# The last stage of a four-layer graph network, written out in ten steps over two buffers, with the normalisation on the scalar engine

## The chip, the core and the metric

The kernel runs on one core of a Trainium2 chip. Its engines work side by side and meet at semaphores: PE (TensorE, matmuls and transposes), DVE (VectorE), ACT (ScalarE), POOL (GpSimd) and SP (SyncE, which here only issues DMAs). The metric is the device time of one execution in microseconds (us), lower is better; the median of several runs is compared.

## What is computed

Four graph layers over 6250 nodes with 96 features and 206250 edges, each followed by a residual and a layer norm. The first three are an attention, a mean aggregation with batch norm, and a pair of graph convolutions. The change concerns the end of the fourth:

```python
def _L3_gnn_ref(x, edge_index, edge_attr, W1, b1, W2, b2):
    src, dst = edge_index[0], edge_index[1]
    msg = jax.nn.relu(x[src] + edge_attr)
    aggr = jax.ops.segment_sum(msg, dst, num_segments=x.shape[0])
    h = x + aggr
    h = jax.nn.relu(h @ W1 + b1) @ W2 + b2
    return x + jax.nn.relu(h)
...
x = _layernorm(x + _L3_gnn_ref(x, edge_index, edge_attr_96, L3_gnn_W1, L3_gnn_b1, L3_gnn_W2, L3_gnn_b2), axis=-1)
```

`_layernorm` subtracts a row's mean and divides by the root of its variance plus 1e-5. The stage in question therefore computes the layer norm of 2x + relu(relu((x + aggr) W1 + b1) W2 + b2) for each node.

## The kernel before

The program runs in stages, each a block with one instruction stream for every engine and a barrier at either end: `setup`, `edge_keys`, `group_starts`, `project`, the attention pass, then (for these inputs) `node_layers`, which does layers two and three with dense matmuls, then the edge pass of the fourth layer (`edge_pass` with kind "relu"), and last `after_edges`, which the change rewrites.

`after_edges` finds `c.x_nodes` (node features, 125 nodes on the partitions, 50 tiles of 96) and `c.sums` (the aggregate, features on the partitions, one column for a node) in SBUF. It works in ten steps (`STEPS`) of five tiles (`ST`), 625 nodes each (`SN`). Columns are cut into `PIECES` of 500 and 125, since 625 fp32 do not fit into one bank of PSUM. `steps` writes the first step out and runs the other nine in a hardware loop (`Fori`).

In a step, ACT copies the five tiles of x to `xs` (L1606); PE transposes them into `ps_t` (L1586); DVE adds the aggregate and writes `st` (L1623); PE multiplies by W1 into `ps_h` (L1591); ACT adds b1, rectifies and writes `hid` (L1609), whose last row of ones carries b2; PE multiplies by W2 back into node order, `ps_n` (L1597); DVE computes max(`ps_n`, 0) + `xs` and adds `xs` once more (L1626, L1628); `layer_norm` takes the statistics per tile (L1059, L1063), waits for ACT's root (L1075), inverts it (L1066) and normalises tile by tile into `rows` (L1068). SP stores `rows` to the output (L1097).

Every buffer exists once. ACT's copy of the next step waits for `rows_ready` of this one, as `xs` is read to the end; the order on each engine is the order of the code, and the waits are on semaphores that count steps. `Chain` makes DVE wait for its own earlier operation where one reads what the other wrote.

The class `Count`, which the new code uses, does the same as `Chain` for written-out code; `node_layers` uses it already. `node_layers` also does its layer norms in ten written-out steps over two buffers, with the normalisation as five `Identity` activations on ACT (L1955) and the shift, minus mean times inverse root, on DVE (L2096).

Of the kernel before, what the change touches and what calls it, by code (L numbers as in the profile page):

```python
# [15 lines left out]
ALU = mybir.AluOpType  # L16
ACT = mybir.ActivationFunctionType
AX_X = mybir.AxisListType.X
F32 = mybir.dt.float32
# [89 lines left out]
def sbuf(nc, name, shape, dt):  # L109

    return nc.sbuf_tensor(f"{name}_{nc.next_id()}", shape, dt)
# [1447 lines left out]

def after_edges(nc, c, out):  # L1560

    with ExitStack() as ctx:
        s = semaphores(nc, ctx, ["x_copied", "turned", "s_ready", "h_done", "h_ready", "out_done", "var_ready", "taken", "root_ready",
                           "rows_ready", "stored", "chain", "ones_made"], "mlp")
        xs = ctx.enter_context(sbuf(nc, "xs", [TN, ST, D], F32))
        st = ctx.enter_context(sbuf(nc, "st", [D, SN], F32))
        hid = ctx.enter_context(sbuf(nc, "hid", [D + 1, SN], F32))
        h = ctx.enter_context(sbuf(nc, "h", [TN, ST, D], F32))
        rows = ctx.enter_context(sbuf(nc, "rows", [TN, ST, D], F32))
        ps_t = ctx.enter_context(psum(nc, "ps_t", [P, 1024], F32))  # L1570
        ps_h = ctx.enter_context(psum(nc, "ps_h", [P, 1024], F32))
        ps_n = ctx.enter_context(psum(nc, "ps_n", [P, ST, D], F32))
        n = Norm(nc, ctx)
        with nc.Block() as block:
            @block.sync
            def _(sp):
                store_steps(sp, s, out, rows[:, :, :])

            @block.tensor
            def _(pe):  # L1580
                def turn(t):
                    pe.wait_ge(s["x_copied"], t + 1)
                    wait(pe, s["s_ready"], t)
                    for k in range(ST):
                        q = psum_tile_at(k)
                        ins = pe.transpose(ps_t[0:D, q:q + TN], xs[:, k, :], c.ident[0:TN, 0:TN])  # L1586
                    ins.then_inc(s["turned"], 1)
                    pe.wait_ge(s["s_ready"], t + 1)
                    wait(pe, s["h_ready"], t)
                    for a, q, w in PIECES:  # L1590
                        ins = pe.matmul(ps_h[0:D, q:q + w], c.w_1[:, :], st[:, a:a + w], start=True, stop=True)  # L1591
                    ins.then_inc(s["h_done"], 1)
                    pe.wait_ge(s["h_ready"], t + 1)
                    pe.wait_ge(s["ones_made"], 1)
                    wait(pe, s["rows_ready"], t)
                    for k in range(ST):
                        ins = pe.matmul(ps_n[0:TN, k, :], hid[:, k * TN:(k + 1) * TN], c.w_2[:, :], start=True, stop=True)  # L1597
                    ins.then_inc(s["out_done"], 1)

                steps(pe, turn)  # L1600

            @block.scalar
            def _(act):
                def turn(t):
                    wait(act, s["rows_ready"], t)
                    act.activation(xs[:, :, :], c.x_nodes[:, ds(t * ST, ST), :], ACT.Copy).then_inc(s["x_copied"], 1)  # L1606
                    act.wait_ge(s["h_done"], t + 1)
                    for a, q, w in PIECES:
                        ins = act.activation(hid[0:D, a:a + w], ps_h[0:D, q:q + w], ACT.Relu, bias=c.b_1[:, 0:1])  # L1609
                    ins.then_inc(s["h_ready"], 1)  # L1610
                    root_of_var(act, c, s, t, n)

                steps(act, turn)

            @block.vector
            def _(dve):
                dve.memset(hid[D:D + 1, :], 1.0).then_inc(s["ones_made"], 1)
                def turn(t):
                    ch = Chain(dve, s["chain"], t, 4)
                    dve.wait_ge(s["turned"], t + 1)  # L1620
                    wait(dve, s["h_done"], t)
                    for a, q, w in PIECES:
                        ins = dve.tensor_tensor(st[:, a:a + w], c.sums[0:D, ds(t * SN + a, w)], ps_t[0:D, q:q + w], ALU.add)  # L1623
                    ins.then_inc(s["s_ready"], 1)
                    dve.wait_ge(s["out_done"], t + 1)
                    ch.then(dve.scalar_tensor_tensor(out=h[:, :, :], in0=ps_n[0:TN, :, :], scalar=0.0, in1=xs[:, :, :],  # L1626
                                                     op0=ALU.max, op1=ALU.add))
                    ch.then(dve.tensor_tensor(h[:, :, :], h[:, :, :], xs[:, :, :], ALU.add))  # L1628
                    wait(dve, s["stored"], t * 16)
                    layer_norm(dve, ch, c, s, t, n, h, rows).then_inc(s["rows_ready"], 1)  # L1630

                steps(dve, turn)
        clear_semaphores(nc, s)


# [706 lines left out]
```

## Time and profile before

| | |
|---|---|
| median of 3 runs | 5845.55 us (5843.9 to 5848.97) |
| the profiled execution's own time | 5837.06 us |
| its span (first to last event on the core) | 5835.3 us |
| PE busy | 3271.9 us (56%) |
| POOL busy | 3210.1 us (55%) |
| DVE busy | 2293.0 us (39%) |
| ACT busy | 968.2 us (17%) |
| DMA queues, mean over the span | 111 GB/s |

The profile is one execution recorded by the chip. Busy times are sums over the whole program; what an engine waits for is read stage by stage. The last of 40 slices of the span, some 146 us, holds the last stage: there POOL is at 0 tenths, PE at 4 and DVE at 3. The stage's window, from the last edge sum at about 5688.7 to the end, is the subject of the rows further down. The page's chain of waits, followed back from the last instruction, names the operations of this stage one after another, each engine in turn.

### The profile page before, as it was taken

How to read it: one execution, taken by the hardware profiler on the slowest of the kernel's cores; microseconds unless marked ns; L12 is line 12 of the kernel's file. 1: busy time of each engine (PE TensorE's matmuls, PEld its weight loads, DVE VectorE, ACT ScalarE, POOL GpSimd, SP SyncE). 2: the span in 40 equal slices, each digit the busy share in tenths (PEclk: the TensorE clock that was granted, in tenths of full speed). 3: DMA queues.
4: the chain of work that ended last, by engine and by line, in shares of the span. 5: the costliest groups of instructions: out<-in, count | busy, mean ns of one | idle time of the engine just before them, and what ended most of it. 6: DMA issues, size and time to landing. Idle time of an engine off the chain costs nothing. (4 is left out here: it accounts for less than half of the span.)

```text
span 5835.3 us, 79505 instructions
## 1 busy us (share of the span) xinstructions
PE 3271.9 (56%) x22508; PEld 3092.7 (53%) x22508; DVE 2293.0 (39%) x3944; ACT 968.2 (17%) x2461; POOL 3210.1 (55%) x3299
## 2 busy tenths in 40 slices
PE   0257777777777777599699995222222222222224
PEld 0157766677767767499699995222222222222222
DVE  3267777787778777600311111111111111111113
ACT  0112222222222222311422121000000000000001
POOL 1067777777777777400100002777777777777770
PEclk9666777666677767599799997555555555555555
DMA  6256666666666666322122332333333333333320
GB/s 79 79 124 163 165 169 160 162 166 170 161 162 166 168 169 161 98 110 117 62 115 110 118 119 74 78 78 76 76 77 76 79 77 76 77 77 77 79 68 17
DMA packets 593573, 646.59 MB, mean 111 GB/s; under 512 B 405750, under 2 KB 444149, under 8 KB 593171
## 3 DMA queue, kind: packets, MB, share of 16 engines
q1 hardware_dynamic: 462547, 399.34, 24.4%
q0 software_dynamic: 130720, 243.74, 17.7%
q8 instruction: 123, 2.02, 0.2%
q14 instruction: 183, 1.50, 0.1%
HBM read 588.36 MB, written 54.36 MB: 110 GB/s over the span
## 5 line engine op out<-in xcount | busy, mean ns | idle before, releaser
L987 POOL DMA_INDIRECT got<-node_table,idx x1616 | 1560.7, 966 | 1228.5 <-DMA idx<-src_in 712.0
L693 POOL DMA_INDIRECT spare<-kv_table,idx x1616 | 1582.3, 979 | 493.3 <-issue 489.4
L1004 PE MATMUL ps_seg<-onehot,msg 128*96 128x42 f32 x3232 | 557.3, 365 | 1550.5 <-ACT msg L1015 1550.5
L1004 PEld LDWEIGHTS ps_seg<-onehot,msg 128*96 128x96 f32 x3232 | 532.4, 277 | 1575.4 <-issue 1575.4
L731 PE MATMUL ps_e<-w_e,local_t 97*128 97x96 f32 x3232 | 614.7, 369 | 489.1 <-DVE key_edge L848 364.8
L1042 DVE TENSOR_TENSOR total<-got,attr 128x768 f32<-128x768 f32 x202 | 195.8, 969 | 1751.1 <-DMA got<-node_table,idx 1751.1
L731 PEld LDWEIGHTS ps_e<-w_e,local_t 97*128 97x128 f32 x3232 | 577.0, 276 | 504.0 <-issue 429.0
L1834 PE MATMUL node_ps<-spare,half_strips 125*125 125x288 bf16 x5000 | 636.1, 287 | 10.2 <-POOL spare L1788 10.2
L1834 PEld LDWEIGHTS node_ps<-spare,half_strips 125*125 125x125 fp8e4 x5000 | 617.3, 137 | 13.8 <-issue 10.4
L720 PE MATMUL ps_pair<-spare,local_t 128*125 128x250 bf16 x2500 | 519.4, 364 | 34.8 <-ACT strips L763 29.3
L763 ACT ACTIVATE strips<-ps_pair 125x500 fp8e4<-125x500 f32 x625 | 387.6, 624 | 627.3 <-PE ps_pair L720 603.1
L1015 ACT ACTIVATE msg<-total 128x768 f32<-128x768 f32 x202 | 170.2, 843 | 1931.7 <-DVE total L1042 1931.7
L720 PEld LDWEIGHTS ps_pair<-spare,local_t 128*125 128x125 bf16 x2500 | 400.9, 191 | 106.0 <-ACT strips L763 104.4
L708 PEld LDWEIGHTS ps_seg<-onehot,msg 128*105 128x105 f32 x3232 | 381.4, 200 | 12.4 <-issue 12.4
L708 PE MATMUL ps_seg<-onehot,msg 128*105 128x42 f32 x3232 | 377.1, 284 | 12.1 <-issue 12.1
L817 DVE TENSOR_TENSOR spare<-ps_const,key_rows 128x3000 bf16<-128x3000 bf16 x200 | 357.2, 1786 | 9.0
L2109 DVE TENSOR_REDUCE whole<-node_ps 125x96 f32<-125x288 f32 x150 | 68.7, 458 | 659.2 <-PE node_ps L1834 659.2
L1834 PE MATMUL node_ps<-parts_b,half_strips 125*125 125x288 bf16 x2500 | 323.2, 287 | 2.6 <-DVE parts_b L2158 2.6
L1834 PEld LDWEIGHTS node_ps<-parts_b,half_strips 125*125 125x125 fp8e4 x2500 | 308.5, 137 | 5.9 <-issue 2.7
L848 DVE TENSOR_TENSOR key_edge<-spare,ps_e 128x768 f32<-128x768 f32 x202 | 191.6, 949 | 177.5 <-DMA spare<-kv_table,idx 172.9
L771 ACT ACTIVATE msg<-clipped 128x64 f32<-128x64 f32 x202 | 52.6, 260 | 1061.7 <-DVE clipped L857 1030.4
L1782 POOL TENSOR_TENSOR spare<-spare 125x480 f32<-125x480 f32 x10 | 10.9, 1093 | 370.0 <-ACT spare L2023 370.0
(218 smaller groups left out, 2858.4 us busy)
## 6 DMA issues: line engine op xcount, KB each, us to landing
half_strips<-adjacency SPq DMA_DIRECT2D x150, 762.9 KB
local_t<-edge_attr_T_in SPq DMA_DIRECT2D x202, 384.0 KB, 7.1
attr<-edge_attr_in SPq DMA_DIRECT2D x201, 384.0 KB, 3.1
rel_row<-rel_rows SPq DMA_DIRECT2D x202, 252.0 KB
adjacency<-strips SPq DMA_DIRECT2D x25, 1525.9 KB
spare<-kv_table,idx POOLq DMA_INDIRECT x1616
got<-node_table,idx POOLq DMA_INDIRECT x1616
keys<-edge_keys SPq DMA_DIRECT2D x1250, 2.0 KB
```

Of the source, the lines that this page charges most:

```text
L693: pool.indirect_dma_start(got[:, slot, g, :], None, c.kv_table[:, :], bass.IndirectOffsetOnAxis(ap=idx[:, h, at:at + 1], axis=0))\
L708: ins = pe.matmul(ps_seg[0:MROWS, 0:WIN], msg[:, k % 2, g, :], onehot[:, k % DEEP, g, :], start=(g == 0), stop=(g == COLS - 1))
L720: ins = pe.matmul(ps_pair[0:TN, (parity + q) % 2, half * WIDE:(half + 1) * WIDE], by_row[:, k % 2, 2 * i + half, :, j], by_key[:, k % 2, 2 ...
L731: ins = pe.matmul(ps_e[:, j, q * D:(q + 1) * D], attr_t[:, slot, g, :], c.w_e[:, :], start=True, stop=True)
L763: act.activation(strips[:, parity, :, q * PAIR:(q + 1) * PAIR], ps_pair[0:TN, (parity + q) % 2, 0:PAIR * TILES].rearrange("p (d t) -> p t ...
L817: dve.tensor_tensor(by_key[:, half, 0:n, :, :], iota.unsqueeze(1).to_broadcast([P, n, WIDE, GCOLS]), key_rows[:, half, 0:n, 0, :].unsqueez ...
L848: dve.tensor_tensor(twice(key_edge[:, :, :]), twice(got[:, slot, :, :])[:, :, :, 0:D], halves(ps_e[:, :, 0:HALF_BT * D]), ALU.mult).then_i ...
L987: pool.indirect_dma_start(got[:, slot, g, :], None, table[:, :], bass.IndirectOffsetOnAxis(ap=idx[:, slot, g:g + 1], axis=0))\
L1004: ins = pe.matmul(ps_seg[0:D, slot, 0:WIN], of[:, slot, g, :], onehot[:, slot, g, :], start=(g == 0), stop=(g == COLS - 1))
L1015: act.activation(msg[:, slot, :, :], total[:, slot, :, :], ACT.Relu).then_inc(msg_made[slot], 1)
L1042: dve.tensor_tensor(total[:, slot, :, :], got[:, slot, :, :], attr[:, slot, :, :], ALU.add)\
L1834: ins = pe.matmul(ps[:, q, :], strip[:, slot, t, q * TN:(q + 1) * TN], parts[:, h * HALF + t, :, :].rearrange("p a f -> p (a f)"), start=( ...
```

## The change

`after_edges` is rewritten; nothing else in the program differs.

- The loop is gone: ten steps are written out for every engine.
- `st`, `hid`, `h`, `rows`, `ps_t`, `ps_n` and the small tiles of the layer norm exist twice, used by even and odd steps. `ps_h` stays single.
- `xs` and its copy are gone: PE transposes straight from `c.x_nodes`.
- PE turns two steps ahead, between the matmuls by W1 and by W2.
- DVE adds the aggregate one step ahead of the layer norm.
- ACT rectifies `ps_n` into a new tile `r`; DVE computes 2x + r in one operation.
- ACT normalises: `Identity` with the inverse root as scale and a shift as bias, five times a step. DVE makes the shift, five values in each partition.
- There are two semaphores for stores, one for each buffer, and one more each for the rectified values, for `h` and for the shift.

```diff
     with ExitStack() as ctx:
...
-        ps_t = ctx.enter_context(psum(nc, "ps_t", [P, 1024], F32))
+        ps_t = ctx.enter_context(psum(nc, "ps_t", [P, 2, 1024], F32))
         ps_h = ctx.enter_context(psum(nc, "ps_h", [P, 1024], F32))
-        ps_n = ctx.enter_context(psum(nc, "ps_n", [P, ST, D], F32))
-        n = Norm(nc, ctx)
+        ps_n = ctx.enter_context(psum(nc, "ps_n", [P, 2, 512], F32))
...
             def _(sp):
-                store_steps(sp, s, out, rows[:, :, :])
+                for t in range(STEPS):
+                    sp.wait_ge(s["rows_ready"], t + 1)
+                    sp.dma_start(step_rows(out, t), rows[:, t % 2, :, :]).then_inc(stored[t % 2], 16)
+                for i in range(2):
+                    sp.wait_ge(stored[i], 16 * (STEPS // 2))
...
                 def turn(t):
-                    pe.wait_ge(s["x_copied"], t + 1)
-                    wait(pe, s["s_ready"], t)
+                    if t >= 2:
+                        pe.wait_ge(s["s_ready"], t - 1)
                     for k in range(ST):
                         q = psum_tile_at(k)
-                        ins = pe.transpose(ps_t[0:D, q:q + TN], xs[:, k, :], c.ident[0:TN, 0:TN])
+                        ins = pe.transpose(ps_t[0:D, t % 2, q:q + TN], c.x_nodes[:, t * ST + k, :], c.ident[0:TN, 0:TN])
                     ins.then_inc(s["turned"], 1)
+
+                turn(0)
+                turn(1)
+                pe.wait_ge(s["ones_made"], 1)
+                for t in range(STEPS):
+                    i = t % 2
                     pe.wait_ge(s["s_ready"], t + 1)
-                    wait(pe, s["h_ready"], t)
                     for a, q, w in PIECES:
...
                     ins.then_inc(s["h_done"], 1)
+                    if t + 2 < STEPS:
+                        turn(t + 2)
                     pe.wait_ge(s["h_ready"], t + 1)
-                    pe.wait_ge(s["ones_made"], 1)
-                    wait(pe, s["rows_ready"], t)
+                    if t >= 2:
+                        pe.wait_ge(s["relu_done"], t - 1)
                     for k in range(ST):
...
                     ins.then_inc(s["out_done"], 1)
...
             def _(act):
-                def turn(t):
-                    wait(act, s["rows_ready"], t)
-                    act.activation(xs[:, :, :], c.x_nodes[:, ds(t * ST, ST), :], ACT.Copy).then_inc(s["x_copied"], 1)
+                def hidden(t):
                     act.wait_ge(s["h_done"], t + 1)
...
                     ins.then_inc(s["h_ready"], 1)
-                    root_of_var(act, c, s, t, n)
+                hidden(0)
+                for t in range(STEPS):
+                    i = t % 2
+                    act.wait_ge(s["out_done"], t + 1)
+                    if t >= 2:
+                        act.wait_ge(s["h_made"], t - 1)
+                    act.activation(r[:, i, :, :], out_rows[i], ACT.Relu).then_inc(s["relu_done"], 1)
+                    if t + 1 < STEPS:
+                        hidden(t + 1)
+                    act.wait_ge(s["var_ready"], t + 1)
+                    act.activation(root[:, i, :], moments[:, i, :, 1], ACT.Sqrt, bias=c.eps[0:TN, 0:1]).then_inc(s["root_ready"], 1)
+                    act.wait_ge(s["shifted"], t + 1)
+                    if t >= 2:
+                        act.wait_ge(stored[i], 16 * (t // 2))
+                    for k in range(ST):
+                        ins = act.activation(rows[:, i, k, :], h[:, i, k, :], ACT.Identity, scale=rstd[:, i, k:k + 1],
+                                             bias=shift[:, i, k:k + 1])
+                    ins.then_inc(s["rows_ready"], 1)
...
             def _(dve):
-                dve.memset(hid[D:D + 1, :], 1.0).then_inc(s["ones_made"], 1)
...
+                dve.memset(hid[D:D + 1, :, :], 1.0).then_inc(s["ones_made"], 1)
+                add_neighbours(0)
+                for t in range(STEPS):
+                    i = t % 2
+                    if t + 1 < STEPS:
+                        add_neighbours(t + 1)
+                    dve.wait_ge(s["relu_done"], t + 1)
+                    if t >= 2:
+                        dve.wait_ge(s["rows_ready"], t - 1)
+                    dve.scalar_tensor_tensor(out=h[:, i, :, :], in0=c.x_nodes[:, tiles(t), :], scalar=2.0, in1=r[:, i, :, :],
+                                             op0=ALU.mult, op1=ALU.add).then_inc(s["h_made"], 1)
...
+                    dve.wait_ge(s["root_ready"], t + 1)
+                    ch.wait(ch.inc(dve.reciprocal(rstd[:, i, :], root[:, i, :])))
+                    dve.scalar_tensor_tensor(out=shift[:, i, :], in0=moments[:, i, :, 0], scalar=-1.0, in1=rstd[:, i, :],
+                                             op0=ALU.mult, op1=ALU.mult).then_inc(s["shifted"], 1)
```

On PE, from the stage's beginning, the kernel before has one step written out and then the loop's body:

```order
L1586 MATMUL ps_t<-ident,xs 96x125 x5
L1591 MATMUL ps_h<-st,w_78 96x500
L1591 MATMUL ps_h<-st,w_78 96x125
L1597 MATMUL ps_n<-w_71,hid 125x96 x5
L127 UNCONDITIONAL_BRANCH
L127 ISA
L1586 MATMUL ps_t<-ident,xs 96x125 x5
L1591 MATMUL ps_h<-st,w_78 96x500
L1591 MATMUL ps_h<-st,w_78 96x125
L1597 MATMUL ps_n<-w_71,hid 125x96 x5
```

In the changed kernel the same stretch of PE, with the first two steps, reads:

```order
L1608 MATMUL ps_t<-ident,x_nodes 96x125 x10
L1618 MATMUL ps_h<-st,w_78 96x500
L1618 MATMUL ps_h<-st,w_78 96x125
L1608 MATMUL ps_t<-ident,x_nodes 96x125 x5
L1626 MATMUL ps_n<-w_71,hid 125x96 x5
L1618 MATMUL ps_h<-st,w_78 96x500
L1618 MATMUL ps_h<-st,w_78 96x125
L1608 MATMUL ps_t<-ident,x_nodes 96x125 x5
L1626 MATMUL ps_n<-w_71,hid 125x96 x5
```

What moved: the transposes of two steps come first, and every later group of five stands between W1 (`ps_h`) and W2 (`ps_n`) of the step two before it.

On ACT the kernel before has, for the first step and the beginning of the loop:

```order
L1606 ACTIVATE xs<-x_nodes 125x480
L1609 ACTIVATE hid<-ps_h,b_85 96x500
L1609 ACTIVATE hid<-ps_h,b_85 96x125
L1075 ACTIVATE ln_root<-ln_moments,eps 125x5
L127 UNCONDITIONAL_BRANCH
L1606 ISA
L1606 ACTIVATE xs<-x_nodes 125x480
```

In the changed kernel ACT begins the stage with these operations of the first two steps:

```order
L1634 ACTIVATE hid<-ps_h,b_85 96x500
L1634 ACTIVATE hid<-ps_h,b_85 96x125
L1643 ACTIVATE r<-ps_n 125x480
L1634 ACTIVATE hid<-ps_h,b_85 96x500
L1634 ACTIVATE hid<-ps_h,b_85 96x125
L1647 ACTIVATE ln_root<-ln_moments,eps 125x5
L1652 ACTIVATE rows<-h,ln_shift,ln_rstd 125x96 x5
L1643 ACTIVATE r<-ps_n 125x480
L1634 ACTIVATE hid<-ps_h,b_85 96x500
```

What moved: the copy to `xs` is gone, the rectified `r` and the five normalisations `rows` are new, and the hidden layer of the next step (`hid`) stands ahead of the root of this one.

On DVE the kernel before has, for the first step:

```order
L1617 MEMSET hid 1x625
L1623 TENSOR_TENSOR st<-sums,ps_t 96x500
L1623 TENSOR_TENSOR st<-sums,ps_t 96x125
L1626 SCALAR_TENSOR_TENSOR h<-ps_n,xs 125x480
L1628 TENSOR_TENSOR h<-h,xs 125x480
L1059 BN_STATS ln_stats<-h 125x6 x5
L1063 BN_AGGR ln_moments<-ln_stats 125x2 x5
L1066 RECIPROCAL ln_rstd<-ln_root 125x5
L1068 TENSOR_SCALAR rows<-h,ln_moments,ln_rstd 125x96 x5
```

In the changed kernel DVE begins with two additions of the aggregate and the first step's layer norm, then comes the addition for the third step:

```order
L1669 MEMSET hid 1x1250
L1665 TENSOR_TENSOR st<-sums,ps_t 96x500
L1665 TENSOR_TENSOR st<-sums,ps_t 96x125
L1665 TENSOR_TENSOR st<-sums,ps_t 96x500
L1665 TENSOR_TENSOR st<-sums,ps_t 96x125
L1678 SCALAR_TENSOR_TENSOR h<-x_nodes,r 125x480
L1682 BN_STATS ln_stats<-h 125x6 x5
L1685 BN_AGGR ln_moments<-ln_stats 125x2 x5
L1688 RECIPROCAL ln_rstd<-ln_root 125x5
L1689 SCALAR_TENSOR_TENSOR ln_shift<-ln_moments,ln_rstd 125x5
L1665 TENSOR_TENSOR st<-sums,ps_t 96x500
L1665 TENSOR_TENSOR st<-sums,ps_t 96x125
```

What moved: the addition `st` stands a step ahead, behind the shift of the step before; one addition to `h` and the normalisation are gone, and the shift is new.

## Rows read from the trace of the kernel before

**Rows 1.** The page's first line.

```profile
span 5835.3 us, 79505 instructions
```

**Rows 2.** Timeline, one step: start us, us, engine, line, operation, count [idle before, releaser].

```profile
5704.48 0.60 ACT L1606 ACTIVATE xs<-x_nodes 125x480 f32 x1 [1.69 <-DVE rows L1068]
5705.13 1.27 PE L1586 MATMUL ps_t<-ident,xs 125*96 125x125 f32 x5 [5.60 <-ACT xs L1606]
5706.57 0.87 DVE L1623 TENSOR_TENSOR st<-sums,ps_t 96x500 f32<-96x500 f32 x2 [2.23 <-PE ps_t L1586]
5707.49 2.40 PE L1591 MATMUL ps_h<-st,w 96*96 96x500 f32 x4 [1.08 <-DVE st L1623]
5709.92 0.93 ACT L1609 ACTIVATE hid<-ps_h,b 96x500 f32<-96x500 f32 x2 [4.84 <-PE ps_h L1591]
5710.90 2.41 PE L1597 MATMUL ps_n<-w,hid 97*125 97x96 f32 x10 [1.02 <-ACT hid L1609]
5713.35 0.66 DVE L1626 SCALAR_TENSOR_TENSOR h<-ps_n,xs 125x480 f32<-125x480 f32 x1 [5.92 <-PE ps_n L1597]
5714.05 0.66 DVE L1628 TENSOR_TENSOR h<-h,xs 125x480 f32<-125x480 f32 x1
5714.83 0.90 DVE L1059 BATCH_NORM_STATS2 ln_stats<-h 125x6 f32<-125x96 f32 x5
5715.88 0.45 DVE L1063 BATCH_NORM_AGGREGATE ln_moments<-ln_stats 125x2 f32<-125x6 f32 x5 [0.15 <-DVE ln_stats L1059]
5716.36 0.30 ACT L1075 ACTIVATE ln_root<-ln_moments,eps 125x5 f32<-125x5 f32 x1 [5.51 <-DVE ln_moments L1063]
5716.69 0.19 DVE L1066 RECIPROCAL ln_rstd<-ln_root 125x5 f32<-125x5 f32 x1 [0.37 <-ACT ln_root L1075]
5716.92 1.29 DVE L1068 TENSOR_SCALAR rows<-h,ln_moments,ln_rstd 125x96 f32<-125x96 f32 x5
```

**Rows 3.** Timeline, the stage's first and last DVE work; waits of SP's queue: total, times, longest.

```profile
5691.01 0.58 DVE L1617 MEMSET hid<- 1x625 f32 x1 [2.31 <-PEq L101]
...
5827.76 1.29 DVE L1068 TENSOR_SCALAR rows<-h,ln_moments,ln_rstd 125x96 f32<-125x96 f32 x5
...
SPq L1574 <- DMA x_out<-rows: 3.9, 1, 3.9
```

**Rows 4.** Windows, 14 us of the last stage: us, busy (instructions) per engine, clock, DMA.

```profile
5695.00:5709.00 14.00, 6.30 (x20) 3.97 (x19) 5.01 (x20) 1.83 (x4) 0.00 (x0) 0.50 0.07 17
```

**Rows 5.** Timeline of the node stage, first three of ten steps.

```profile
2423.14 0.66 DVE L2091 TENSOR_TENSOR spare<-spare,x_nodes 125x480 f32<-125x480 f32 x1
...
2425.80 0.17 DVE L2096 SCALAR_TENSOR_TENSOR ln_shift<-ln_moments,ln_rstd 125x5 f32<-125x5 f32 x1
...
2426.01 1.90 ACT L1955 ACTIVATE x_nodes<-spare,ln_shift,ln_rstd 125x96 f32<-125x96 f32 x5 [0.46 <-DVE ln_shift L2096]
...
2430.58 1.09 POOL L1777 TENSOR_TENSOR spare<-spare 125x480 bf16<-125x480 f32 x1 [0.87 <-ACT spare L1972]
...
2430.95 0.75 DVE L2096 SCALAR_TENSOR_TENSOR ln_shift<-ln_moments,ln_rstd 125x5 f32<-125x5 f32 x1
...
2431.73 1.90 ACT L1955 ACTIVATE x_nodes<-spare,ln_shift,ln_rstd 125x96 f32<-125x96 f32 x5 [1.04 <-DVE ln_shift L2096]
...
2437.45 1.90 ACT L1955 ACTIVATE x_nodes<-spare,ln_shift,ln_rstd 125x96 f32<-125x96 f32 x5 [1.04 <-DVE ln_shift L2096]
```

**Rows 6.** Groups by shape, last stage: count, busy us, mean ns, idle before.

```profile
L1597 PE MATMUL ps_n<-w,hid 97*125 97x96 f32 x100 | 24.1, 427 | 10.2 <-ACT hid L1609 10.2
```

**Rows 7.** Windows of 4 us in the attention stage.

```profile
1004.00:1008.00 4.00, 4.00 (x26) 3.89 (x26) 3.81 (x7) 0.26 (x1) 3.09 (x4) 0.50 0.61 131
...
1012.00:1016.00 4.00, 2.88 (x32) 2.72 (x31) 3.93 (x7) 0.26 (x1) 3.09 (x4) 1.00 0.77 166
...
1020.00:1024.00 4.00, 2.92 (x19) 2.71 (x20) 3.83 (x8) 0.26 (x1) 2.85 (x4) 0.68 0.59 206
```

**Rows 8.** Timeline, ACT's first operation of the node stage.

```profile
2419.76 0.31 ACT L1952 ACTIVATE ident_h<-ident 125x125 bf16<-125x125 f32 x1 [11.30 <-PEq L2283]
```

More of the change, by code:

```diff
@@ L1562, in after_edges, with sb, tiles @@
     with ExitStack() as ctx:
[L1563 to L1569, printed above, removed]
-        ps_t = ctx.enter_context(psum(nc, "ps_t", [P, 1024], F32))
+        s = semaphores(nc, ctx, ["turned", "s_ready", "h_done", "h_ready", "out_done", "relu_done", "h_made", "var_ready",
+                                 "root_ready", "shifted", "rows_ready", "stored0", "stored1", "chain", "ones_made"], "mlp")
+        stored = [s["stored0"], s["stored1"]]
+        def sb(name, shape):
+            return ctx.enter_context(sbuf(nc, name, shape, F32))
+        st = sb("st", [D, 2, SN])
+        hid = sb("hid", [D + 1, 2, SN])
+        r = sb("r", [TN, 2, ST, D])
+        h = sb("h", [TN, 2, ST, D])
+        rows = sb("rows", [TN, 2, ST, D])
+        stats = sb("ln_stats", [TN, 2, ST, 6])
+        moments = sb("ln_moments", [TN, 2, ST, 2])
+        root = sb("ln_root", [TN, 2, ST])
+        rstd = sb("ln_rstd", [TN, 2, ST])
+        shift = sb("ln_shift", [TN, 2, ST])
+        ps_t = ctx.enter_context(psum(nc, "ps_t", [P, 2, 1024], F32))
         ps_h = ctx.enter_context(psum(nc, "ps_h", [P, 1024], F32))
-        ps_n = ctx.enter_context(psum(nc, "ps_n", [P, ST, D], F32))
-        n = Norm(nc, ctx)
+        ps_n = ctx.enter_context(psum(nc, "ps_n", [P, 2, 512], F32))
+        out_rows = [ps_n[0:TN, i, 0:ST * D].rearrange("p (k f) -> p k f", f=D) for i in range(2)]
+        def tiles(t):
+            return slice(t * ST, (t + 1) * ST)
         with nc.Block() as block:
@@ L1587, in turn @@
                     ins.then_inc(s["turned"], 1)
+                turn(0)
[3 more added lines that the diff above has]
+                    i = t % 2
                     pe.wait_ge(s["s_ready"], t + 1)
-                    wait(pe, s["h_ready"], t)
                     for a, q, w in PIECES:
-                        ins = pe.matmul(ps_h[0:D, q:q + w], c.w_1[:, :], st[:, a:a + w], start=True, stop=True)
+                        ins = pe.matmul(ps_h[0:D, q:q + w], c.w_1[:, :], st[:, i, a:a + w], start=True, stop=True)
@@ L1598, in turn @@
                     ins.then_inc(s["out_done"], 1)
-                steps(pe, turn)
             @block.scalar
             def _(act):
-                def turn(t):
-                    wait(act, s["rows_ready"], t)
-                    act.activation(xs[:, :, :], c.x_nodes[:, ds(t * ST, ST), :], ACT.Copy).then_inc(s["x_copied"], 1)
+                def hidden(t):
                     act.wait_ge(s["h_done"], t + 1)
                     for a, q, w in PIECES:
-                        ins = act.activation(hid[0:D, a:a + w], ps_h[0:D, q:q + w], ACT.Relu, bias=c.b_1[:, 0:1])
+                        ins = act.activation(hid[0:D, t % 2, a:a + w], ps_h[0:D, q:q + w], ACT.Relu, bias=c.b_1[:, 0:1])
@@ L1615, in _, with add_neighbours @@
             @block.vector
             def _(dve):
-                dve.memset(hid[D:D + 1, :], 1.0).then_inc(s["ones_made"], 1)
-                def turn(t):
-                    ch = Chain(dve, s["chain"], t, 4)
+                ch = Count(dve, s["chain"])
+                def add_neighbours(t):
                     dve.wait_ge(s["turned"], t + 1)
-                    wait(dve, s["h_done"], t)
+                    if t >= 2:
+                        dve.wait_ge(s["h_done"], t - 1)
                     for a, q, w in PIECES:
-                        ins = dve.tensor_tensor(st[:, a:a + w], c.sums[0:D, ds(t * SN + a, w)], ps_t[0:D, q:q + w], ALU.add)
+                        ins = dve.tensor_tensor(st[:, t % 2, a:a + w], c.sums[0:D, t * SN + a:t * SN + a + w],
+                                                ps_t[0:D, t % 2, q:q + w], ALU.add)
@@ L1624, in turn @@
                     ins.then_inc(s["s_ready"], 1)
[L1625 to L1630, printed above, removed]
```

12 lines of the change are left out of this document (9 added, 3 removed).

## The prediction

> **What bounds the kernel now.** I read the page first, then the windows of the last stage, the timeline of one of its steps, and last the timeline of the node stage, because that stage is already written in the form that this change gives to the last one. The span is 5835.3 us [rows 1]; the change touches only what lies behind the last edge sum, some 145 us.
>
> Two consecutive steps of that stage read alike, so one stands in [rows 2]. Its thirteen operations do not overlap at all: each starts where the one before it ended, on another engine or on the same one. ACT copies x (0.60), PE turns it (1.27), DVE adds the neighbours (0.87), PE multiplies by W1 (2.40), ACT rectifies (0.93), PE multiplies by W2 (2.41), DVE adds twice (0.66 and 0.66), takes statistics (0.90 and 0.45), ACT takes the root (0.30), DVE inverts (0.19) and normalises (1.29). That is 12.9 us of work in one line, and about 0.9 us of gaps between the engines. The start of the normalisation moves from 5716.92 in this step to 5827.76 in the tenth [rows 2, 3], eight steps later, so a step takes 110.84 / 8 = 13.86 us. In 14 us PE is busy 6.30, DVE 5.01 and ACT 1.83, and TensorE's granted clock is 0.50, its lower level of 1.2 GHz [rows 4]. The stage is bound by the order of the work, not by an engine: the reader should see that no engine is busy for half of it.
>
> **The change, part by part.** The removed operations first. The copy of x on ACT goes: 0.60 of work, 0.65 until PE follows it [rows 2]. One of DVE's two additions goes: 0.66, or 0.70 until the next starts [rows 2]. Five normalisations leave DVE (1.29) and come to ACT, where the node stage does the same five in 1.90 [rows 2, 5]. Added are a rectifying read of PSUM on ACT and one small multiplication on DVE, the shift. The shift took 0.17 in the node stage when GpSimd was idle and 0.75 when a GpSimd addition of 1.09 us lay across it, both ending at about 2431.7 [rows 5]; in the last stage GpSimd has no work, so I take 0.17. The read of PSUM does not occur in this form. The copy of the same 125x480 values from SBUF took 0.60, and the rectifying of 625 columns out of PSUM took 0.93 [rows 2]; the size is that of the first, so I take 0.60 and keep 0.93 for the range.
>
> What sets the new step is a loop through two buffers. There are two loops to compare.
>
> The PE loop. PE's order is now multiply by W1 (step t), turn (step t+2), multiply by W2 (step t), multiply by W1 (step t+1). From W1's start to ACT's rectifying are 5709.92 - 5707.49 = 2.43, from there to W2's start 0.98 [rows 2]. The turning of step t+2 lies in that gap: it needs only sums that DVE made earlier, and five transposes occupy PE for about as long as ACT works there. One matmul of W2 lasts 0.43 in the mean and ten of them 2.41 [rows 2, 6], so they start (2.41 - 0.43) / 9 = 0.22 apart and the next group can start after 2.2. The loop is 2.43 + 0.98 + 2.2 = 5.6 us, at the lower clock. The same spacing gives 1.1 for the five transposes, 0.1 over the gap of 0.98.
>
> The loop of ACT and DVE. Rectify (0.60, and 0.04 to reach DVE), then addition, statistics, root, inverse and shift, then five normalisations, then the next step's rectifying on the same engine. In the node stage the stretch from the addition's start to the first normalisation is 2426.01 - 2423.14 = 2.87 and the normalisations 1.90 [rows 5]. The loop is 0.64 + 2.87 + 1.90 = 5.4 us. ACT does 0.60 + 0.93 + 0.30 + 1.90 = 3.7 us of work in it, DVE 0.87 + 0.66 + 0.90 + 0.45 + 0.19 + 0.17 = 3.2: neither is full. The hidden layer's rectifying stands between ACT's first rectifying and its root; it starts when W1 is done, about 2.2 after the first, and ends at 3.1, while the variance is ready at about 2.75. So it delays the root by 0.3, which leaves 5.4 + 0.3 = 5.7 less the little by which one ACT operation starts ahead of the end of the last: the two loops fit into each other with nothing to spare.
>
> The stalls. Behind ACT's wait for the variance stand the root and the normalisations, and PE's next W2 waits for none of them; behind DVE's wait for the root stands the next step's addition of the neighbours, which PE needs. That third loop (W1, hidden rectifying, root, inverse, shift, addition, W1) is 2.43 + 0.98 + 0.30 + 0.23 + 0.21 + 0.92 = 5.1 us and is covered by 5.6. The stores: the last one lands 3.9 us after the queue began to wait for it [rows 3], and with two buffers it has over one step of 5.6, so it costs nothing; over a single buffer ACT's normalisations would have to wait for it. The memset of the hidden layer's row of ones grows from 625 to 1250 values, at most 2 x 0.58 = 1.16 [rows 3], beside PE's first turning of 1.27, so nothing.
>
> The Trainium skill, page "ScalarE: Activation LUTs", section "Rules for kernel authors", speaks against the move to ACT: multiplications and additions belong on VectorE. Here five normalisations do take 1.29 on DVE and 1.90 on ACT [rows 2, 5], so the rule holds for the operation; with it the loop of ACT and DVE would be 4.6 instead of 5.4, and the step would still be the 5.6 of PE at the lower clock, so the rule would gain time only if the clock rose.
>
> **The sum.** Work begins at 5691.01 with DVE's memset [rows 3]. Turning 1.27 and adding 0.92 bring the first W1 to about 5693.3 (PE has by then turned the second step too); 2.43 + 0.98 + 2.45 bring the first rectifying to 5699.2. Nine steps at 5.5, between the two loops, make 49.5: 5748.7. The last step's chain of 5.4 ends at 5754.1. In the kernel before, the last normalisation ends at 5827.76 + 1.29 = 5829.05 and the span 6.25 later [rows 1, 3]; the same tail gives 5760.3. That is 5835.3 - 5760.3 = 75.0 us less. The profiled execution's own time is 5837.06, so such a one would be 5762.1; the median of the runs shown is 5845.55, 8.5 us above it, and I set the forecast against the median: 5770.6.
>
> **Rivals.**
> The clock rises and stays up. In the attention stage a stretch with PE busy for 4.00 of 4.00 us stands at 0.50, one shortly after at 1.00, and two stretches on, with PE busy 2.92, it is 0.68 again [rows 7]. [...] If it stays, PE's loop falls to about 3.5 and the other loop alone sets 5.4: 9 x 0.1 = 0.9 less, and up to half of the 6.1 us of PE's first three groups, in all 5766.7 to 5769.7. The Trainium skill, page "TensorE: Matmul & The Clock Gate", Part 1, says that the lower clock is the default and that activity releases it; by that rule this rival is what comes.
>
> The groups on PE do not run into each other. Each group waits for another engine, and if each costs its full length, 1.27 + 2.40 + 2.41 = 6.1 [rows 2] and 0.1 of hand-overs, a step is 6.2: 9 x 0.7 = 6.3 more, 5776.9. With the rectifying at 0.93 the loop of ACT and DVE is 5.7 and gives 5772.4, inside that.
>
> The steps do not overlap. Then only the operations count: 13.86 - 0.65 - 0.70 + 0.64 + 0.21 + 0.61 = 13.97, or 1.1 us more in ten steps: 5846.7. Against it stand the waits, which let PE and DVE run a step ahead.
>
> Slower: the instructions do not come fast enough. Ten written-out steps run through once, where a loop repeats the same few. On entering the node stage ACT stood idle for 11.30 us [rows 8], which bounds from above what a wait for new code costs. Over 7.5 us a step it would eat the whole gain; at 11.30 in each of ten steps the time is 5845.55 - 75.0 + 113.0 = 5883.6. Against it: the node stage, written out in the same manner, starts its normalisations 5.72 us apart twice running [rows 5], with no room for such a wait.
>
> **How the numbers follow.** Forecast (steps of 5.4 to 5.6): 0.60. Clock up throughout: 0.15. PE's groups apart: 0.17. No overlap: 0.04. Slower: 0.04. Faster by over 0.2% (11.7 us, about what a measurement of this kernel can tell from no change) are the first three: 0.92; within it the fourth, 0.04; slower the fifth, 0.04. The range runs from the rival with the upper clock, 5766.7, less the 1.7 us that the lowest run shown lies under the median, and some 3 for operations on ACT that start ahead of the last one's end: 5762; up to the apart groups, 5776.9, with the 3.4 us of the highest run and as much again for waits at each hand-over that I took at 0.04: 5784.
>
> **What would show it.** Right: normalisations of neighbouring steps 5.4 to 5.6 apart, PE busy nearly all the time at the lower clock or about 60% at the upper, the shift at 0.17, five normalisations in 1.90, first work to last normalisation about 63 us, and nothing different ahead of 5690. Wrong: gaps on PE before W1 (the addition came late behind DVE's wait for the root), gaps on ACT before the normalisations over 0.1 us, a step over 6.2, or idle time that nothing releases.

## The result, and the profile after

The changed kernel takes 5760.32 us (median of 4 runs, 5757.64 to 5763.9), the kernel before 5844.73 us (4 runs, 5839.09 to 5848.97). The ratio is 0.9857, with a 95% interval of 0.9839 to 0.9874. The forecast was 5770.6 us in a range of 5762 to 5784: the direction is right, the time lies 1.7 us below the range.

The profiled execution took 5760.57 us in all, with this first line of the page, which answers [rows 1]:

```profile
span 5758.8 us, 79291 instructions
```

Now one step of the last stage, from the timeline (start us, us, engine, line, operation, count, idle before). It stands against [rows 2]:

```profile
5730.32 2.29 PE L1618 MATMUL ps_h<-st,w 96*96 96x500 f32 x4
5730.56 0.57 ACT L1643 ACTIVATE r<-ps_n 125x480 f32<-125x480 f32 x1
...
5731.17 0.66 DVE L1678 SCALAR_TENSOR_TENSOR h<-x_nodes,r 125x480 f32<-125x480 f32 x1 [1.71 <-ACT r L1643]
5731.86 0.90 DVE L1682 BATCH_NORM_STATS2 ln_stats<-h 125x6 f32<-125x96 f32 x5
...
5732.41 1.25 PE L1608 MATMUL ps_t<-ident,x_nodes 125*96 125x125 f32 x5
5732.65 0.93 ACT L1634 ACTIVATE hid<-ps_h,b 96x500 f32<-96x500 f32 x2 [1.52 <-PE ps_h L1618]
5732.79 0.45 DVE L1685 BATCH_NORM_AGGREGATE ln_moments<-ln_stats 125x2 f32<-125x6 f32 x5
5733.48 0.29 ACT L1647 ACTIVATE ln_root<-ln_moments,eps 125x5 f32<-125x5 f32 x1
...
5733.63 2.41 PE L1626 MATMUL ps_n<-w,hid 97*125 97x96 f32 x10
5733.80 0.19 DVE L1688 RECIPROCAL ln_rstd<-ln_root 125x5 f32<-125x5 f32 x1 [0.56 <-ACT ln_root L1647]
5734.02 0.17 DVE L1689 SCALAR_TENSOR_TENSOR ln_shift<-ln_moments,ln_rstd 125x5 f32<-125x5 f32 x1
5734.10 0.87 DVE L1665 TENSOR_TENSOR st<-sums,ps_t 96x500 f32<-96x500 f32 x2
5734.22 1.90 ACT L1652 ACTIVATE rows<-h,ln_shift,ln_rstd 125x96 f32<-125x96 f32 x5 [0.46 <-DVE ln_shift L1689]
...
5735.84 2.29 PE L1618 MATMUL ps_h<-st,w 96*96 96x500 f32 x4
```

Three engines now work side by side. PE goes round in 5735.84 - 5730.32 = 5.52 us: W1 2.33 until ACT rectifies the hidden layer, 0.98 until W2 starts, 2.21 until the next W1. The transposes lie across the 0.98 (they start 0.24 ahead of it). This is the PE loop of the prediction, 0.1 shorter than forecast. ACT is free for the next step at almost the same moment (5734.22 + 1.90 is 5736.12, and W2 ends at 5733.63 + 2.41 = 5736.04), so this trace alone doesn't say which of the two loops sets 5.52; the experiments do. Some steps are shorter. These three rows of ACT show the other loop:

```profile
5714.68 0.55 ACT L1643 ACTIVATE r<-ps_n 125x480 f32<-125x480 f32 x1
...
5718.11 1.90 ACT L1652 ACTIVATE rows<-h,ln_shift,ln_rstd 125x96 f32<-125x96 f32 x5 [0.45 <-DVE ln_shift L1689]
...
5719.92 0.55 ACT L1643 ACTIVATE r<-ps_n 125x480 f32<-125x480 f32 x1
```

From one rectifying to the next are 5.24 us, where 5.4 was forecast: the rectifying itself takes 0.55, and each ACT operation starts about 0.09 ahead of the end of the last (5718.11 + 1.90 is 5720.01). Which loop holds goes with the clock, but with a delay. In the windows (busy time and count for PE, PEld, DVE, ACT and POOL, then the granted clock) three stretches of the stage read, against 0.50 throughout in [rows 4]:

```profile
5697.00:5704.00 7.00, 7.00 (x27) 5.48 (x27) 3.15 (x15) 3.57 (x10) 0.00 (x0) 0.50 0.01 2
5704.00:5711.00 7.00, 6.28 (x29) 3.91 (x29) 4.10 (x18) 4.82 (x13) 0.00 (x0) 0.80 0.17 40
...
5718.00:5725.00 7.00, 7.00 (x28) 5.48 (x27) 4.00 (x18) 5.21 (x14) 0.00 (x0) 0.50 0.17 43
```

The clock was up for part of the third and fourth step and fell again. The 5.24 above lies behind that fall, at 0.50: while the clock was up, PE got ahead and had to wait for DVE before W1, and after the fall ACT and DVE went on setting the step until PE, at some 5.5 us a round, had used up its lead:

```profile
5713.67 2.40 PE L1618 MATMUL ps_h<-st,w 96*96 96x500 f32 x4 [1.50 <-DVE st L1665]
...
5719.29 2.29 PE L1618 MATMUL ps_h<-st,w 96*96 96x500 f32 x4
```

From 5709.43 on the rectifyings are 5.25, 5.24 and 5.25 us apart, then 5.39, then 5.52 again. The beginning and the end of the stage, against [rows 3]:

```profile
5687.83 0.19 DVE L1033 TENSOR_TENSOR sums<-sums,ps_seg 96x42 f32 x1 [3.87 <-PE ps_seg L1004]
...
5690.30 2.31 PE L1608 MATMUL ps_t<-ident,x_nodes 125*96 125x125 f32 x10 [2.67 <-PEq L101]
5690.46 1.10 DVE L1669 MEMSET hid<- 1x1250 f32 x1 [2.44 <-PEq L101]
...
5698.46 0.57 ACT L1643 ACTIVATE r<-ps_n 125x480 f32<-125x480 f32 x1 [2.50 <-PE ps_n L1626]
...
5747.11 0.57 ACT L1643 ACTIVATE r<-ps_n 125x480 f32<-125x480 f32 x1
...
5750.57 1.90 ACT L1652 ACTIVATE rows<-h,ln_shift,ln_rstd 125x96 f32<-125x96 f32 x5 [0.45 <-DVE ln_shift L1689]
```

The last edge sum ends at 5688.02, so the stage from there to the end of the span takes 70.78 us. In the kernel before it ends at 5688.70 and the stage takes 146.6:

```profile
5688.50 0.20 DVE L1033 TENSOR_TENSOR sums<-sums,ps_seg 96x42 f32 x1 [3.88 <-PE ps_seg L1004]
```

The stage therefore lost 75.8 us, where 75.0 was forecast. The rest of the 84.4 us between the medians is not in the stage.

### The profile page after: what moved, and what is told of

It is laid out like the page before. It is cut to its first block and busy times, and to the rows that moved or that the text cites. A ratio compares the mean times of both kernels' runs of the same rounds, so it can differ in the third digit from the quotient of the medians.

```text
span 5758.8 us, 79291 instructions
## 1 busy us (share of the span) xinstructions
PE 3291.9 (57%) x22508; PEld 3119.2 (54%) x22508; DVE 2277.4 (40%) x3894; ACT 985.3 (17%) x2511; POOL 3202.5 (56%) x3299
## 5 line engine op out<-in xcount | busy, mean ns | idle before, releaser
L1892 PEld LDWEIGHTS node_ps<-spare,half_strips 125*125 125x125 fp8e4 x5000 | 617.5, 137 | 13.7 <-issue 10.4
L708 PEld LDWEIGHTS ps_seg<-onehot,msg 128*105 128x105 f32 x3232 | 401.0, 208 | 12.4 <-issue 12.4
L708 PE MATMUL ps_seg<-onehot,msg 128*105 128x42 f32 x3232 | 395.5, 292 | 12.3 <-issue 12.3
```

Source lines behind the costliest of these rows:

```text
L708: ins = pe.matmul(ps_seg[0:MROWS, 0:WIN], msg[:, k % 2, g, :], onehot[:, k % DEEP, g, :], start=(g == 0), stop=(g == COLS - 1))
L1892: ins = pe.matmul(ps[:, q, :], strip[:, slot, t, q * TN:(q + 1) * TN], parts[:, h * HALF + t, :, :].rearrange("p a f -> p (a f)"), start=( ...
```

## The experiments

"The stage" is the stretch from the end of the last edge sum to the end of the span. One theory was to be tested on the stage (two loops, PE's at the lower clock and that of ACT and DVE at the upper), and one question behind it: where do the other 8.6 us come from? Five of the variants (turn_late, two_hidden, one_store_buffer, late_norm and late_norm_mended) were executed once each, so of these only the stage in the trace is read, not the time of the kernel.

### The two kernels again

> The kernel before, unchanged, timed against itself, for the 8.6 us that the medians show beyond what the last stage lost in the trace. If they are scatter of the stages ahead (one theory), its ratio is 1.000 within 0.002, and its trace puts the last edge sum some 5 us to either side of 5688.7, with the stage behind it 146.6 us as before. If they are a property of the program (the rival: the position of the code, say), it keeps near 5844 and the changed kernel keeps 84 below it.

> The changed kernel, unchanged, against the kernel before on the same chip. Scatter theory: the ratio moves towards 1 - 75.8/5840 = 0.9870, and the stage behind the last edge sum is 70.8 us again. Program theory: the ratio stays at 0.9856 or below. In both the steps are 5.52 us apart where the granted clock is 0.50 and about 5.24 where it is 1.00.

> The changed kernel once more, for the size of the gain against many runs of before. If what the medians showed beyond the stage is scatter of the stages ahead, the ratio lies at 0.987 (75.8 to 77.5 us of some 5850) within 0.0015, and the stage behind the last edge sum is 69 to 71 us. If the program itself is quicker elsewhere, it lies at 0.9857 or below.

The kernel before against itself came to a ratio of 1.0002 (0.9993 to 1.0011), with 5863 to 5883 us for single runs on that chip. The changed kernel came to 0.9861 (0.9846 to 0.9876) on the same chip and to 0.9874 (0.9857 to 0.9890) on another. Its stage took 69.11 and 68.69 us, that of the kernel before 146.66. The scatter ahead of the stage was much larger than the 5 us expected. The last edge sum in the trace of the kernel before, then of the changed one:

```profile
5733.54 0.20 DVE L1033 TENSOR_TENSOR sums<-sums,ps_seg 96x42 f32 x1 [3.88 <-PE ps_seg L1004]
```

```profile
5711.10 0.19 DVE L1033 TENSOR_TENSOR sums<-sums,ps_seg 96x42 f32 x1 [3.88 <-PE ps_seg L1004]
```

That place stood at 5688 in both first traces. The fourth layer's edge pass alone, from the first to the last of its 202 additions, took 2068.8 us in the first trace of the kernel before and 2095.0 in this one of the same kernel (count, shortest, median and longest in ns, first and last start):

```profile
L1042 DVE TENSOR_TENSOR total<-got,attr x202: 957/959/1031, 3614.8 to 5683.6; 128x768 f32<-128x768 f32 x101
```

```profile
L1042 DVE TENSOR_TENSOR total<-got,attr x202: 957/959/1033, 3633.6 to 5728.6; 128x768 f32<-128x768 f32 x101
```

Part of that may be the chip, which is not on record for the first two traces: the changed kernel's edge pass on the chip of the later one took 2091.7, near its 2095.0. But on that one chip, too, the last edge sum ended between 5711.3 and 5733.7 in four traces. So the stages ahead, which the change doesn't touch, move by tens of us between executions and chips, while the last stage repeats within 0.1 us in the kernel before and within 2.1 us in the changed one. The three ratios are worth 83.6, 81.6 and 74.1 us, a mean of 79.8, each with some 9 or 10 us to either side. The stage's 75.8 to 78.0 lies inside all three intervals. Nothing speaks for a gain elsewhere, but these runs could not tell one of 2 or 3 us.

### The steps written out, and nothing else

> The kernel before with its ten steps written out instead of looped, one buffer of each, same order. Overlap theory: a step loses only the loop's own register waits and falls from 13.86 to about 13.4 us, so the kernel gains 3 to 6 us (ratio 0.999 to 1.000). Rival, that writing out is what gains: steps well under 10 us. If the position of the code matters to the stages ahead, it shows here too, as 8 us that the stage itself doesn't lose.

```diff
-                steps(pe, turn)
+                for t in range(STEPS):
+                    turn(t)
```

(the same on ACT and DVE, and for the stores on SP.) A step took 13.55 us instead of 13.86 and the stage 143.8; the ratio was 0.9995 (0.9986 to 1.0004).

```profile
5725.74 1.29 DVE L1068 TENSOR_SCALAR rows<-h,ln_moments,ln_rstd 125x96 f32<-125x96 f32 x5
...
5739.29 1.29 DVE L1068 TENSOR_SCALAR rows<-h,ln_moments,ln_rstd 125x96 f32<-125x96 f32 x5
```

Writing out saves 2.8 us of the stage. The other 73 come with the second buffers and the new order, that is, with overlap: the operations taken out and put in cancel almost (13.97 against 13.86 us a step in the prediction's sum), though no run changed the operations alone. And the steps of straight code came 13.55 or 13.56 us apart throughout, without a wait for instructions, which was the forecast's slower rival.

### The transposes behind W2

> The changed kernel with the five transposes moved from between W1 and W2 to behind W2. PE-loop theory: they are no longer beside ACT's hidden rectifying, so PE's loop grows by their 1.05 us, from 5.52 to about 6.5 us a step at the lower clock, and the stage behind the last edge sum from 70.8 to about 79 us. Rival, that the ACT and DVE loop of 5.24 sets the step: PE has slack, and the step stays at 5.24 to 5.6.

```diff
-                    if t + 2 < STEPS:
-                        turn(t + 2)
                     pe.wait_ge(s["h_ready"], t + 1)
...
                     ins.then_inc(s["out_done"], 1)
+                    if t + 2 < STEPS:
+                        turn(t + 2)
```

PE in the timeline, at a granted clock of 0.50:

```profile
5745.30 2.41 PE L1624 MATMUL ps_n<-w,hid 97*125 97x96 f32 x10 [1.02 <-ACT hid L1634]
5747.51 1.25 PE L1608 MATMUL ps_t<-ident,x_nodes 125*96 125x125 f32 x5
5748.55 2.29 PE L1618 MATMUL ps_h<-st,w 96*96 96x500 f32 x4
5751.86 2.41 PE L1624 MATMUL ps_n<-w,hid 97*125 97x96 f32 x10 [1.02 <-ACT hid L1634]
```

The step is 6.56: the transposes' 1.04 came on top of 5.52, and PE idles for 1.02 where they had been. So PE's loop sets the step at the lower clock, and the place of the transposes was worth a whole us a step. But the stage took 73.37, not 79, as the first steps ran at the upper clock and were 5.24 apart all the same, set by the other loop:

```profile
5720.00:5726.00 6.00, 4.98 (x33) 3.58 (x32) 3.15 (x15) 3.77 (x10) 0.00 (x0) 1.00 0.01 3
...
5744.00:5750.00 6.00, 4.98 (x19) 3.80 (x18) 2.95 (x15) 3.54 (x9) 0.00 (x0) 0.50 0.16 40
```

### PE's loop cut

> The hidden layer's PSUM tile twice (and the transposes' once, to make room), so that PE multiplies by W1 for the next step ahead of W2 for this one; DVE adds the neighbours two steps ahead. PE-loop theory: the loop is cut, what is left of PE is its own work, some 5.3 us at the lower clock (1.05 + 2.1 + 2.2), beside the ACT and DVE loop of 5.24; steps of 5.25 to 5.3, stage 69 to 70 us. Rival, that something else held the 5.52: steps stay there.

```diff
+                    if t + 1 < STEPS:
+                        times_w1(t + 1)
                     if t + 2 < STEPS:
                         turn(t + 2)
                     pe.wait_ge(s["h_ready"], t + 1)
```

(`times_w1` holds the two matmuls by W1; `ps_h` has two halves, `ps_t` one, and `add_neighbours(t + 2)` stands where `t + 1` did.) All nine gaps between ACT's rectifyings are 5.24 to 5.27, in stretches with the clock mostly up as at 0.50:

```profile
5753.00:5762.00 9.00, 6.19 (x36) 4.76 (x35) 5.65 (x30) 5.44 (x16) 0.00 (x0) 0.88 0.21 52
5762.00:5771.00 9.00, 8.98 (x33) 6.74 (x31) 5.49 (x28) 5.44 (x16) 0.00 (x0) 0.50 0.21 52
```

The loop of ACT and DVE is left, as expected. For the lower clock this rests on one round of PE's whole work, from W1 at 5761.29 to W1 at 5766.57, 5.28 us instead of 5.52; the last steps turn nothing. The stage was nevertheless 73.1, longer than the changed kernel's: the first rectifying came 14.2 us behind the last edge sum, not 10.4, since PE, ahead of the first W2, now also multiplies the second step by W1, and waits for DVE's addition before it. I had not counted that.

### The normalisation back on DVE

> The changed kernel with the five normalisations back on DVE (as subtract and multiply, without the shift). PE-loop theory: the step is set by W1, hidden rectifying, W2 on PE, so it stays at 5.52 us at the lower clock, and the kernel is the same within 2 us (only the last step's chain is 0.8 shorter). Rival, that the ACT and DVE loop sets it: it falls by 0.6 to 0.8 us a step, to 4.7 to 4.9, and the kernel by 6 to 8 us more.

```diff
+                    for k in range(ST):
+                        ins = dve.tensor_scalar(rows[:, i, k, :], h[:, i, k, :], moments[:, i, k, 0:1], rstd[:, i, k:k + 1],
+                                                ALU.subtract, ALU.mult)
+                    ins.then_inc(s["rows_ready"], 1)
```

(in place of the shift, with ACT's five activations taken out.) Both theories missed. The step became longer at the lower clock, 5.93 us, and 4.82 in one step at the upper; the stage took 71.47 and the ratio was 0.9877 (0.9862 to 0.9892). The timeline shows why:

```profile
5752.27 2.40 PE L1618 MATMUL ps_h<-st,w 96*96 96x500 f32 x4
...
5754.71 0.93 ACT L1634 ACTIVATE hid<-ps_h,b 96x500 f32<-96x500 f32 x2 [1.93 <-PE ps_h L1618]
5755.53 0.29 ACT L1647 ACTIVATE ln_root<-ln_moments,eps 125x5 f32<-125x5 f32 x1
...
5755.86 0.19 DVE L1681 RECIPROCAL ln_rstd<-ln_root 125x5 f32<-125x5 f32 x1 [0.97 <-ACT ln_root L1647]
5756.09 1.29 DVE L1685 TENSOR_SCALAR rows<-h,ln_moments,ln_rstd 125x96 f32<-125x96 f32 x5
5757.29 0.86 DVE L1658 TENSOR_TENSOR st<-sums,ps_t 96x500 f32<-96x500 f32 x2
...
5758.20 2.40 PE L1618 MATMUL ps_h<-st,w 96*96 96x500 f32 x4
```

W1, hidden rectifying, root, inverse, normalisation, addition, W1: the third loop of the prediction, which had 5.1 us with the short shift on DVE, has 5.93 with five normalisations there. So the move to ACT, whose 1.90 against DVE's 1.29 look like a loss, keeps DVE's queue short in front of the one operation that PE waits for. In the one step at the upper clock, 4.82 is less than the changed kernel's 5.24, as the prediction had it for a risen clock.

### One buffer for the stores

> The changed kernel with the normalised rows in one buffer, so ACT's normalisation waits for the store of the step before. If the second buffer hides the store (theory), the step becomes 1.90 for the normalisations plus some 4.1 for issue and landing, 6.0 to 6.4 us, and the stage 75 to 79 us. If the store lands earlier than the next normalisation anyway (rival), the step stays at 5.24 to 5.52.

```diff
-                    if t >= 2:
-                        act.wait_ge(stored[i], 16 * (t // 2))
+                    if t >= 1:
+                        act.wait_ge(stored[1 - i], 16 * ((t + 1) // 2))
```

(and `rows` without its second half.) The steps went to 6.40 to 6.54 us and the stage to 78.53. ACT in the timeline:

```profile
5743.96 1.90 ACT L1652 ACTIVATE rows<-h,ln_shift,ln_rstd 125x96 f32<-125x96 f32 x5 [1.61 <-DMA x_out<-rows]
...
5750.40 1.90 ACT L1652 ACTIVATE rows<-h,ln_shift,ln_rstd 125x96 f32<-125x96 f32 x5 [1.65 <-DMA x_out<-rows]
```

From the end of one step's normalisations, 5745.86, the next waits until 5750.40: 4.5 us for a store. The second buffer hides it wholly; without it the stage would lose about 8 to 10 us.

### A later normalisation

> two_hidden with ACT normalising a step late (behind the next step's rectifying), and DVE's addition of the neighbours put into its wait for the root. This cuts the ACT and DVE loop to about 4.0 us, ACT's own work being 3.7. Theory: PE alone sets the step then, 5.3 us at the lower clock, and about 4.0 where the clock is granted in full; stage 57 to 70 us, by how long the clock stays up. Rival, that hand-overs set the step: it stays near 5.3 at either clock.

```diff
                     ins.then_inc(s["var_ready"], 1)
+                    if t + 2 < STEPS:
+                        add_neighbours(t + 2)
...
                     if t + 1 < STEPS:
                         hidden(t + 1)
+                    if t >= 1:
+                        normalise(t - 1)
                     act.wait_ge(s["var_ready"], t + 1)
```

(on top of two_hidden; the addition at the head of DVE's step goes.) A miss: 8.05 to 9.01 us a step while there is anything to turn, stage 97.63. PE's matmuls by W1 wait for the addition, which now stands behind the statistics:

```profile
5751.34 0.45 DVE L1695 BATCH_NORM_AGGREGATE ln_moments<-ln_stats 125x2 f32<-125x6 f32 x5
5751.70 0.83 DVE L1676 TENSOR_TENSOR st<-sums,ps_t 96x500 f32<-96x500 f32 x2
...
5752.59 2.40 PE L1614 MATMUL ps_h<-st,w 96*96 96x500 f32 x4 [3.51 <-DVE st L1676]
```

> late_norm with DVE's addition of the neighbours ahead of its wait for the rectified values again. Its steps of 8 to 9 us came, by this theory, from the loop W2, rectify, addition, statistics, neighbours' addition, W1, W2, as W1 of the next step waited for a DVE operation that stood behind this step's statistics. Without it: 4.4 to 5.3 us a step, 4.4 where the clock is granted in full, 5.3 where it is half. Rival, that the later normalisation itself cost it: steps stay over 6.

```diff
+                    if t + 2 < STEPS:
+                        add_neighbours(t + 2)
                     dve.wait_ge(s["relu_done"], t + 1)
...
                     ins.then_inc(s["var_ready"], 1)
-                    if t + 2 < STEPS:
-                        add_neighbours(t + 2)
```

With the addition ahead of that wait again, the steps are 3.24 to 5.93 us with the clock going up and down, 4.2 in the mean, and the stage takes 64.85: the shortest so far. The rival is out; the expected range of 4.4 to 5.3 was too narrow at both ends.

> late_norm_mended again, timed. By the traces so far its stage is 64.85 us against 68.7 to 70.8 of the changed kernel, so it should be 4 to 6 us quicker than that one: stage 63 to 66 us, ratio to the kernel before 0.9860 (81.8 us of some 5850), with an interval of 0.0015 that doesn't tell it from the changed kernel's 0.986 to 0.987. Rival, that the short stage was an accident of the clock in one run: stage 68 to 70 us.

The ratio is 0.9861 (0.9844 to 0.9878), 5788.35 against 5870.09 us. The stage took 59.41, less than either theory said: here the clock stayed up and the steps were 2.9 to 4.3 us, most of them 3.5 to 4.0.

```profile
5738.00:5745.00 7.00, 5.50 (x39) 4.18 (x38) 5.24 (x27) 5.04 (x13) 0.00 (x0) 1.00 0.01 2
5745.00:5752.00 7.00, 5.24 (x35) 3.89 (x34) 6.00 (x29) 6.42 (x17) 0.00 (x0) 1.00 0.26 64
```

In its stage this version beats both kernels, by 4 to 11 us against the changed one; the whole kernel's time can't show that beside the scatter.

> late_norm with the neighbours' addition kept in DVE's wait for the root but for a step further ahead (three buffers of its result, PE turning three steps ahead). PE's W1 then never waits for this step's statistics. ACT's own work of 3.7 us and PE's of 5.3 at the lower or 2.7 at the upper clock are left: steps of 3.8 to 5.3. The first rectifying comes 3 to 4 us later, since PE multiplies ahead first, so the stage is 60 to 69 us, and the kernel the same as the changed one within 0.2%, or faster by up to 8 us.

```diff
-                    if t + 2 < STEPS:
-                        turn(t + 2)
+                    if t + 3 < STEPS:
+                        turn(t + 3)
```

(on top of late_norm, with `add_neighbours(t + 3)` behind the statistics and three buffers of `st`.) A miss for the stage: 6.84 us a step at the lower clock, 5.32 in the one at the upper, stage 78.08, ratio 0.9891 (0.9874 to 0.9907). The last steps, which turn nothing, took 4.13 at the lower clock. The transposes go into a single PSUM tile and now wait for the addition that empties it:

```profile
5757.61 0.83 DVE L1677 TENSOR_TENSOR st<-sums,ps_t 96x500 f32<-96x500 f32 x2
...
5758.49 1.28 PE L1608 MATMUL ps_t<-ident,x_nodes 125*96 125x125 f32 x5 [1.43 <-DVE st L1677]
```

## Why the prediction was right and wrong

The mechanism held in its main terms. From the last edge sum to the first rectifying: forecast 10.5 us, measured 10.44. Nine steps: 49.5 against 48.65 (5698.46 to 5747.11). The last chain: 5.4 against 5.36. From the last normalisation to the end: 6.25 against 6.33. Together 71.6 against 70.78. (The stage of before begins at 5690.82 with ACT's copy, not with the memset at 5691.01; as the copy goes, the sum doesn't feel it.) The shift took 0.17, the five normalisations 1.90, and the rectifying out of PSUM 0.55 to 0.57 against the 0.60 that was taken from the copy of the same size, with 0.93 as the other end.

The step that failed is the one from the profiled execution to the median. The prediction worked out 5762.1 for an execution like the profiled one and then added 8.5 us, because that one lay 8.5 under the median of the runs. The addition says that the changed kernel's runs would lie above such an execution by as much. They did not: 5760.57 profiled, 5760.32 in the median, 1.5 and 1.8 us from the 5762.1. So the term was 8.5 and measured -0.25. It is the distance of one execution from the median of three, and such a distance is scatter: in the seven later sets of several runs the profiled execution lay between 20.0 us under the median (after_third) and 7.8 above it (before_again), under it in six. The runs of before that followed ranged from 5856 to 5885 on four chips. Where in the program the 8.5 arose no trace shows. The 45 us by which before_again's last edge sum comes later than the first trace's are for the most part 17.3 ahead of the node stage (its ACT begins at 2437.04, not 2419.76 as in [rows 8]) and 26.2 in the edge pass. The range made the same mistake: it allowed 1.7 us below for the runs, the spread of three, where the comparison's own interval of 0.0035 is some 20 us wide. As a ratio the forecast was 0.9872, which lies inside all three measured intervals, so the gain of 75 us is not what was wrong. Stated for the stage, the forecast was off by 0.8 us in this trace, and by 2.5 and 2.9 in the two later ones.

The smaller term is the step: 5.24 to 5.52 instead of 5.4 to 5.6. A W1 that follows a W2 without a gap takes 2.29, not 2.40, and ACT's operations overlap by 0.09. The 5.5 of the sum stood between the two loops; nine steps came to 5.41 in the mean, 0.85 us less in all. In the two later traces, where more steps ran at the upper clock, the nine steps are 1.4 and 1.9 us under the forecast, and the first rectifying comes at 9.21 and 9.35 instead of 10.5.

The rivals. The clock did rise, as that rival had it, but it didn't stay: 0.80 and 0.68 in two of nine stretches of 7 us, otherwise 0.50, though PE was busy for the whole of several of these. A step saved 0.28 (5.24 against 5.52), where the rival had 0.1 against the 5.5 of the sum and 0.2 against PE's loop. The groups of PE did not stay apart (5.52, not 6.2). The steps overlapped, and no wait for instructions shows in them. Two of the signs named for being wrong did appear. ACT waits 0.46 us before its normalisations in every step, for the inverse and the shift; the sum held that wait already, as the 2.87 of the node stage contains the same 0.46 [rows 5], so the limit of 0.1 was set wrongly. And PE waited 1.50 us before one W1 (5713.67), when the clock had put it ahead.

One sentence of the part on the change was wrong: with the normalisation left on DVE, the step "would still be the 5.6 of PE". norm_on_dve shows 5.93. I weighed the place of the normalisation against two of the three loops, and the third, which has the addition behind DVE's normalisation, became the longest. The Trainium skill, "ScalarE: Activation LUTs", "Rules for kernel authors", would have it on VectorE: the trace agrees for the operation by itself (1.29 against 1.90) and disagrees for the step at the lower clock (5.93 against 5.52). Likewise the stores were right to be put at nothing, since the buffer hides 4.5 us (one_store_buffer), and the place of the transposes, taken as cover for ACT, is worth 1.04 at the lower clock (turn_late).

What stays open: why the clock was up in some steps and not in others, and whether 2 or 3 us of the gain lie outside the stage.

## What to carry to other kernels

In a pipelined stage, write down every loop that goes through the engines' queues, with each engine's order, and take the longest; then move an operation on paper and work out all of them again, as what matters of it is which wait it stands in front of. A stage bound by order can be forecast to 1 to 3 us of 71 from rows of its own operations, but the forecast of the whole time inherits the scatter of everything else, so carry the difference of the trace to the median of many runs and let the range hold that scatter. Running further ahead costs its work once, before the first result comes out: 3.8 us here, against 0.28 a step at the lower clock.

## What the runs showed of the hardware

PE was busy 7.00 of 7.00 us at a granted clock of 0.50 for a stretch of the changed kernel (5718 to 5725), and went on at 0.50; in late_norm_timed, busy 5.24 of 7.00, it held 1.00 for over 20 us. So in these stretches PE's busy time, as the profile counts it, does not tell which level is granted. At the upper clock the ten matmuls by W2 took 1.23 to 1.33 us instead of 2.41 and the four by W1 1.29 instead of 2.40.

ACT and DVE start an operation up to 0.09 us ahead of the end of the one before it in their queue (the addition at 5734.10 starts while the shift, 5734.02 and 0.17, still runs), so sums of durations come out a little too long.
